# An FFN-attention-FFN kernel: GpSimd's transfers wait for TensorE's layer-1 blocks, ScalarE normalises all gathered rows

### What does this kernel compute?

```python
x = x + 0.5 * ffn(layernorm(x), W1, b1, W2, b2)
x = x + attn(layernorm(x), ...)          # a scan over 512 steps, 16 sequences
x = x + 0.5 * ffn(layernorm(x), W1, b1, W2, b2)

def ffn(x, W1, b1, W2, b2):              # 8192 rows of 128, 8 experts, 512 hidden
    h = int(x[:, :2].sum(axis=1)) mod 8
    sel = [h, (h + 1) mod 8]
    for e in range(8):
        w = any(sel == e) / 2
        acc += w * (relu(x @ W1[e] + b1[e]) @ W2[e] + b2[e])
```

### What was edited?

GpSimd's `normalise` is taken out. ScalarE normalises tile j + 2 between `x_high` of tile j + 1 and the second `high` of tile j. GpSimd's gathers of tile j + 4 wait for layer 1 of tile j for the first expert (`h_ready[0]`), its scatters of tile j - 3 for that of the second (`h_ready[1]`).

```diff
--- before.py
+++ after.py
@@ -467,19 +467,6 @@
                             in_=O[tile.slot][:, s, :], in_offset=None,
                             bounds_check=N - 1, oob_is_err=False).then_inc(scat[tile.slot], 16)
 
-                def normalise(tile, s):
-
-                    a = G[tile.slot][:, s, :]
-                    if s == 0:
-                        pool.wait_ge(gath[tile.slot], tile.moved())
-                        pool.wait_ge(xt_ready, (tile + -2).done())
-                        if tile.j == 2:
-                            pool.wait_ge(xn_ready, (tile + -1).done())
-                    ins = g.tensor_scalar(xn[tile.k][:, s, 0:D - 1], a[:, 0:D - 1], a[:, D + 1:D + 2], a[:, D:D + 1], ALU.mult,
-                                          ALU.add)
-                    if s == SUB - 1:
-                        ins.then_inc(xn_ready, 1)
-
                 pool.wait_ge(route_ready, 1 + r)
                 pool.wait_ge(rows_out[r], 32 if r == 0 else 16 * (NPAIR // 2))
                 pool.wait_ge(zero_row, 16)
@@ -491,14 +478,13 @@
                     if j + AHEAD < NJ:
                         if j + AHEAD >= SLOTS:
                             pool.wait_ge(res_done, (tile + (AHEAD - SLOTS)).done())
+                        pool.wait_ge(h_ready[0], tile.done())
                         gather(tile + AHEAD, idx)
-                    if j + 2 < NJ:
-                        normalise(tile + 2, 0)
                     if j >= BEHIND:
                         pool.wait_ge(o_ready, (tile + -BEHIND).done())
+                        if tile.valid():
+                            pool.wait_ge(h_ready[1], tile.done())
                         scatter(tile + -BEHIND, idx)
-                    if j + 2 < NJ:
-                        normalise(tile + 2, 1)
 
         @block.scalar
         def _(act):
@@ -584,6 +570,8 @@
 
                 def normalise(tile):
                     act.wait_ge(gath[tile.slot], tile.moved())
+                    if tile.j >= 2:
+                        act.wait_ge(xt_ready, (tile + -2).done())
                     for s in range(SUB):
                         g = G[tile.slot]
                         ins = nc.scalar.activation(xn[tile.k][:, s, 0:D - 1], g[:, s, 0:D - 1], ACT.Identity,
@@ -598,6 +586,8 @@
                     high(tile, 0)
                     if j + 1 < NJ:
                         x_high(tile + 1)
+                    if j + 2 < NJ:
+                        normalise(tile + 2)
                     high(tile, 1)
 
             ffn(0)
```

### Where does the old version spend its time?

One profiled execution on the slowest core, in us unless ns is written; L12 is line 12 of the kernel. 1 busy time (PEld: TensorE's weight loads), 2 busy tenths in 40 slices (PEclk: granted clock), 3 DMA queues, 4 the chain that ended last, 5 costly groups with the idle time before them and its releaser, 6 DMA issues.

```text
span 689.5 us, 15461 instructions
## 1 busy us (share of the span) xinstructions
PE 578.9 (84%) x5193; PEld 466.1 (68%) x5193; DVE 453.3 (66%) x1022; ACT 261.0 (38%) x378; POOL 432.0 (63%) x584
## 2 busy tenths in 40 slices
PE   0298799899989998994799759599898899989995
PEld 0154688679767977892466527398687678778894
DVE  6885566567656765773887687257665667666674
ACT  2465343334333433430988200234343334334341
POOL 2045878778877887632016601767778877877844
PEclk9997999999999999997999979899999999999998
DMA  9993111111121112105303370211111111211200
GB/s 249 327 176 61 44 42 45 44 43 44 40 44 44 36 32 40 30 21 147 98 0 63 63 124 5 47 35 45 44 40 44 43 43 44 44 43 34 29 25 5
DMA packets 46425, 41.87 MB, mean 61 GB/s; under 512 B 6486, under 2 KB 39596, under 8 KB 46355
## 3 DMA queue, kind: packets, MB, share of 16 engines
q1 hardware_dynamic: 35378, 21.65, 14.6%
q0 software_dynamic: 9984, 18.81, 11.3%
q10 hardware_dynamic: 992, 0.44, 0.3%
HBM read 23.93 MB, written 18.74 MB: 62 GB/s over the span
## 4 chain that ended last, share of the span: by engine, by line
PE 42%; another core or an unknown queue 20%; DVE 12%; issue 9%; ACT 9%; POOL 3%; DMA 3%; SPq 2%; POOLq 0%; ACTq 0%; DVEq 0%
PE ps L750 10%; PE ps L734 7%; PE ps L732 6%; PE ps L733 6%; ACT hhi L577 6%; PE ps L752 5%; PE ps L714 3%; DVE hlo L994 2%; POOL G L458 2%; SPq L343 2%; ACT xhi L583 1%; PE ps L768 1%; DVE X L1065 1%; DVE bn L1044 1%
## 5 line engine op out<-in xcount | busy, mean ns | idle before, releaser
L994 DVE SCALAR_TENSOR_TENSOR hlo<-ps,hhi 128x1024 f16<-128x1024 f32 x156 | 190.9, 1224 | 161.0 <-ACT hhi L577 127.6
L577 ACT ACTIVATE hhi<-ps 128x1024 f16<-128x1024 f32 x156 | 159.9, 1025 | 299.3 <-remote 175.4
L750 PE MATMUL ps<-w2s,hhi 128*128 x1248 | 227.6, 273 | 4.4 <-issue 4.0
L752 PE MATMUL ps<-w2s,hlo 128*128 x1248 | 217.3, 219 | 4.0 <-issue 2.7
L458 POOL DMA_INDIRECT G<-rows,places x156 | 157.8, 1011 | 79.7 <-issue 37.9
L732 PE MATMUL ps<-xhi,w1s 128*128 128x256 f16 x624 | 171.7, 275 | 27.9 <-DVE xlo L989 12.0
L734 PE MATMUL ps<-xhi,w1s 128*128 128x256 f16 x624 | 171.2, 274 | 1.0 <-issue 0.5
L733 PE MATMUL ps<-xlo,w1s 128*128 128x256 f16 x624 | 171.3, 274 | 0.7 <-issue 0.5
L750 PEld LDWEIGHTS ps<-w2s,hhi 128*128 128x128 f16 x1248 | 122.4, 98 | 22.3 <-issue 9.1
L752 PEld LDWEIGHTS ps<-w2s,hlo 128*128 128x128 f16 x1248 | 122.0, 98 | 10.3 <-issue 8.3
L465 POOL DMA_INDIRECT out<-O,places x78 | 80.4, 1030 | 34.3 <-issue 22.0
(11 more groups left out here) (217 smaller groups left out, 516.4 us busy)
## 6 DMA issues: line engine op xcount, KB each, us to landing
rows<-X SPq DMA_DIRECT2D x2, 2080.0 KB, 22.9
rows<-X SPq DMA_DIRECT2D x4, 1040.0 KB, 8.4
X<-in_L_attn_x SPq DMA_DIRECT2D x8, 512.0 KB, 7.2
X<-x1d SPq DMA_DIRECT2D x8, 512.0 KB, 7.2
G<-rows,places POOLq DMA_INDIRECT x156
w1r<-in_L_ffn_W SPq DMA_DIRECT2D x1, 2048.0 KB, 10.7
x1d<-O,places POOLq DMA_INDIRECT x78
out<-O,places POOLq DMA_INDIRECT x78
```

The lines of the kernel that those rows point to most:

```text
L577: nc.scalar.activation(hhi[tile.k][e][:], H[e], ACT.Relu).then_inc(hi_done[e], 1)
L750: nc.tensor.matmul(Y[tile.k][:, s, :], hhi[tile.k][e][:, c, tok], w, start=first, stop=False, skip_group_check=True)
L752: ins = nc.tensor.matmul(Y[tile.k][:, s, 0:P], hlo[tile.k][e][:, c, tok], wh, start=False, stop=(e == 1 and c == CH - 1), skip_group_check ...
L994: v.scalar_tensor_tensor(out=hlo[tile.k][e][:], in0=H[e], scalar=0.0, in1=hhi[tile.k][e][:], op0=ALU.max, op1=ALU.subtract).then_inc(lo_do ...
```

### What were the times without the change?

| what | value |
|---|---|
| time, median of 3 | 693.17 us |
| the profiled execution's time, and its span | 691.4 us, 689.5 us |
| TensorE busy (matmul) | 578.9 us, 84% |
| VectorE busy | 453.3 us, 66% |
| ScalarE busy | 261.0 us, 38% |
| GpSimd busy | 432.0 us, 63% |
| gathers (L458), 156 | 157.8 us, mean 1011 ns |
| scatters (L465), 78 + 78 | 80.4 + 80.2 us, means 1030 and 1029 ns |
| GpSimd's normalisation (L478), 148 | 74.2 us, mean 502 ns |
| mean granted TensorE clock | 0.964 |

### What was expected?

The prediction saw late relus and a GpSimd without room holding dense tiles at 6.15 us, above TensorE's 5.48 us floor. Falling to about 5.55 us saves 0.6 us x 66 = 40 us: 653.5 us, predicted 654, range 644 to 677.

### What happened to the run time?

Run time went up by 2.6%.

The kernel after takes 710.62 us (median of 9 runs, 707.48 to 712.52) against 693.07 us for the kernel before beside it: a ratio of 1.026, 95% interval 1.0232 to 1.0288. The profiled execution took 709.25 us, its span is 707.5 us (689.5 before). The change is slower by 2.6%, where 654 us was predicted.

What follows compares the result with a forecast made beforehand.

Steps and rivals of the forecast that it cites:

- That TensorE was not at its floor, and that the floor is 5.48 us a tile: Dense part of both FFN passes: 6.15 us a tile, against second relus every 5.48 us behind the last gathers.
- That late relus on ScalarE carry the loss: Dense part: ScalarE idles 4.63 us before a tile's second relu, against 1.55 us; this delays VectorE's low half, then layer 1.
- an unfortunate phase: Steady part of both passes: GpSimd's DMA work lies at a drifting phase against TensorE's blocks; no size of its own.
- That GpSimd needs 5.3 us a tile after the change, so the spacing falls to 5.55 us: Dense part: without two tensor_scalars GpSimd falls from 6.0 to about 5.3 us; spacing from 6.15 to 5.55, saving 40 us.
- the sum: Some 33 dense tiles in each of two passes: 0.6 us x 66 = 40 us saved, giving 653.5 us.
- 4 x 1.3: GpSimd's remaining two scatters and two gathers a tile: 4 x (1.0 + 0.3), put at about 5.3 us.
- That ScalarE has room for the normalisation: Between copy of x and second relu: two normalisations, at most about 0.8 us a tile, fit into 1.55 us idle.
- That the waits cost no data, and put GpSimd's work between two relus: Rows are gathered four tiles ahead, so waits cost no data; gathers held between two relus, scatters to the next stretch.
- The way to the other side: GpSimd falls behind its waits, ScalarE delays every second relu: 6.3 us a tile, 10 us more, 703 us; slower 0.09.

### Why was the prediction wrong?

The main cause: GpSimd set the pace before, its own work filling 97% of the 6.28 us of a tile, and the change replaced that limit by a longer one. GpSimd now waits for TensorE's completion signals, starts four indirect transfers in a row on such a signal, and a signal that falls due inside the run is raised only behind it. The trace of the kernel after shows the loop: a relu starts on the signal at 209.13, GpSimd's first gather at 209.89, the fourth transfer ends at 214.79; the next tile's layer-1 block ends at 213.36 but its relu starts at 215.59. That is 6.46 us, of which 2.2 us is the late signal; tiles vary, and their mean is 6.48 us. With ScalarE's normalisation placed behind the second relu, the same loop shows in most tiles, at 6.6 us a tile. With the gathers of 33 of a pass's 39 tiles left out, and the rest of the change in place, no signal was over 0.5 us late in the middle of pass one, a tile fell to 5.49 us and the kernel from 708.8 to 650.5 us on the same chip. The second cause is the end of the passes, told below.

- **That TensorE was not at its floor, and that the floor is 5.48 us a tile.** Right. The kernel with the gathers left out runs at 5.49 us.
- **That late relus on ScalarE carry the loss.** Right. Their reason was not seen: ScalarE sat idle 4.63 us because the signal that it waited for was late (the relu started at 220.02, the matmuls it waited for ended at 216.54 by the record), and that was put down to an unfortunate phase.
- **That GpSimd needs 5.3 us a tile after the change, so the spacing falls to 5.55 us.** This step failed, and 40 us of the sum hung on it. That GpSimd had no room before was read rightly: it stood 0.17 us a tile. GpSimd's own work did fall, to 4.8 us a tile, and by 79 us of busy time over the span. But the step priced GpSimd's own work alone and put the waits on TensorE at nothing: GpSimd now stands 1.62 us a tile in front of them, and the loop through them takes 6.46 us. (The sum's 4 x 1.3 is 5.2 and not 5.3, which changes nothing.) Without the waits the relief brought nothing either. GpSimd's two normalisations had split the four transfers of a tile into pairs. With the normalisation moved alone, GpSimd ran six transfers in a burst, a tile took 7.0 us and the kernel 736.4 us, 5.9% more than before. That this is due to the lost pauses is not shown: short dummy instructions in their place, on another chip, left it 5.2% above before. The cause of these 5.9% stays open.
- **That ScalarE has room for the normalisation.** Right within a small sum. Two took 0.87 us (at most about 0.8 was estimated). Computed additionally in the kernel before, on another chip, they cost 0.5%; placed behind the second relu instead, the kernel took 715.4 us and not less than the kernel after.
- **That the waits cost no data, and put GpSimd's work between two relus.** The first half is right, the second is not. Gathers wait for the first block, but the signal of the second block is there before they are out, so the scatters follow 0.3 us behind them, and the run of four lies across the next signal. The kernel with both was faster than with the move alone: 1.021 to 1.026 of before against 1.059. Alone they cost 9.1%, because GpSimd's normalisation then hung behind the scatters and TensorE waited 1.2 us a tile for it.
- **What was left out: the end of a pass.** The scatters' wait bunched six of them at the end, TensorE's last signal came 4.2 us late, and each pass ended 3.8 us later behind its last copy of x, 7.6 of the 18 us that the profiled span grew. In the kernel with the gathers left out the same six scatters held that signal 4.2 us as well. Taking the scatters' wait away in the last four steps made one run of eight transfers, in which a signal came 7.5 us late, and gave 711.7 against 708.8 us: no gain.
- **The way to the other side, 703 us by GpSimd falling behind and ScalarE pushing the second relu.** The direction came, by another mechanism: GpSimd stands more than before and does not fall behind. The 6.3 us a tile that this case named was already the pace before (6.28 us, not the 6.15 us that the sum began from).

The Trainium skill, on the page "TensorE: Matmul & The Clock Gate", section "The cost: per-tile semaphore tail", says of matmuls packed into parts of the array that their semaphore increments serialize, at about 26 ns each. The 0.24 us from the matmul's recorded end to the relu, with the gathers left out, leaves room for one; the 2.2 us of the kernel after do not follow from it, and the measurement decides. The page "Perfetto Trace Analysis" of the Trainium skill, section "Summary: the profiler window per engine type", says that TensorE's record ends by an estimate and leaves out the propagation of semaphores. The trace agrees: the lateness of 2.2 us stands in no matmul's row, only in the idle time of its waiters, as "remote".

Open: by what path a transfer of GpSimd holds TensorE, and whether only the signal is late or the matmul itself ends late, as its end is modelled; how long a pause is needed (0.5 to 0.7 us did not do; alternate pauses of 0.7 and 1.5 us, with the waits alone, left 2 of 110 signals late); why the move alone costs 5.9%; and why the kernel without the scatters' wait in the last four steps equals the kernel before on one chip and is 2.5% slower on another (the unchanged kernel after was not run on the first of the two).

### What carries over to other kernels?

An engine that looks full may well set the pace, as GpSimd did here, and relieving it still brings nothing where the next limit lies as high. So before relieving it, look at who is late. Where several engines that wait for one signal all start long behind its matmul, the signal is late, and it bounds the tile once the full engine has room. A wait that starts a burst on a signal can lay the burst across the next signal, so follow the loop once around with durations before adding it, and look at the last tiles by themselves. Two parts of a change can each be bad alone (5.9% and 9.1% here) and mild together, so neither can be judged without the other.

### What did the runs show of the hardware?

- In a run of eight indirect transfers of GpSimd, some 1.3 us from one to the next, TensorE advanced three matmuls each 1.4 us with no wait that the profile shows (its rows say "issue"), against 0.33 us otherwise, and ScalarE stood 9.03 us. The last six transfers of that run were all scatters, so this does not take a gather.
- With four transfers in a run of 4.9 us a signal that fell due inside came 2.2 us late; with six scatters in 7.4 us one came 4.2 us late, with gathers in the body of the pass and without. With pairs of scatters and 3.2 us between two pairs, in the kernel with the gathers left out, none of 118 was late by more than 0.5 us. Of 57 late signals of the kernel after, 47 came 0.5 to 1.3 us behind the end of a run.
- The same kernel before took 693 us on two chips and 720 us on a third, and ratios moved with it: the kernel without the scatters' wait in the last four steps was at 0.998 there and at 1.025 on another.
